# A fused MetaFormer block on one core: all pipeline steps written out, and the last two groups' outputs moved to buffers and stores of their own

## The chip, the cores and the metric

The kernel runs on one core of one Trainium2 chip. The metric is the device time of one execution in microseconds (us). TensorE is called PE, VectorE DVE, ScalarE ACT, GpSimd POOL and SyncE SP, as in the profile. Three executions of the kernel before took 2049.29, 2049.61 and 2052.06 us, median 2049.61 us.

## The reference, cut to what matters

The input x has shape (4, 128, 128, 128): 4 images, 128 channels, 128*128 pixels. Each pixel is a token with 128 channels. Everything is done per token, in float32:

```
t0  = norm(x) * g0 + b0                      # two norms folded into one
t1  = t0 + silu(norm(t0)*g1 + b1) @ W_out    # "att"
w   = (norm(t1)*g2 + b2) @ W_whiten
t   = t1 + sigmoid(w @ W_recep) * (relu(w @ W_key)**2 @ W_value)
x1  = x + 2 * t                              # the block is applied to the image and to its
                                             # transpose and both are added: the same result twice
p   = softmax(norm(x1) @ router_w + router_b), the top 2 of 8 experts, rescaled
out = x1 + sum over the 2 chosen experts of p_e * (norm(x1) @ expert_w[e] + expert_b[e])
```

## The kernel before

The tokens are cut into GROUPS = 128 groups of 512 (four tiles of 128). The kernel is a software pipeline written out by hand: in step s every engine works on several groups at once, on group s+2 (load and transpose of x), s (t0), s-1 (att, t1), s-2 (key, receptance), s-3 (value, x1), s-4 (router and experts) and, behind that, on the sums over the experts of groups s-5 and s-6 and the output of group s-7. There are GROUPS + DEPTH = 135 steps, 0 to 134. Each engine has its own instruction stream made by its own function step(s, q); they meet only at semaphores.

run_steps (L314) lays the steps out. Steps 0 to 8 (FIRST_LOOPED = 9) are straight-line code. Steps 9 to 124 are 29 rounds of a hardware loop whose body is four steps (UNROLL = 4). Steps 125 to 134 are straight-line code again. In the loop the values that semaphores are compared with come from registers.

The sum over the eight experts is not done by a compute engine for groups 0 to 124 in full: POOL issues accumulating DMAs (SBUF to SBUF, with an add). For one group these are, in the order of the code, halves (1024 KB, L954 through add_halves(.., 4, halves_added)), quarters (512 KB), experts (256 KB) and the addition of x1 (256 KB, L958), and for another group the addition of x to t1 (256 KB, L958, semaphore carried_ready). So each step issues 2.25 MB of such DMAs, five of them, and POOL waits for the earlier ones in front of the later ones: the short instructions on a tile named paced (L968, L980, L1010) stand behind these waits and show them. L980 stands behind the landing of the quarters, L1010 behind the landing of the experts' and halves' DMAs, L968 behind DVE's weighting of the group before (L903).

Two places tie these DMAs to the other engines. turn_x on DVE (L763) transposes x of group s+2 into the slot that group s-2 had, and waits for carried_ready of group s-2, whose DMA POOL issues right behind L980 in the same step. And DVE's transpose of a finished group into y_out (L913) waits for y_sum_ready. SP then stores the group as four DMAs of 64 KB (L357).

The last three groups are summed differently. For group 125 DVE adds the halves. Groups 126 and 127 (direct(g)) are summed by PE: turn_sum (L413) transposes the weighted terms tile by tile in SUM_ORDER and accumulates them in PSUM, tile 1 being the one that ACT weights (L667), with nine terms, tiles 0 and 2 being half summed by DVE (L809), with five terms, and tile 3 with nine. PE does this in steps 131 and 132. ACT copies the sums out of PSUM into y_out only in steps 133 and 134 (L651), behind waits for last_y_turned and for the store that used the same one of y_out's two slots; SP stores each as one DMA of 256 KB (L353).

Of the kernel before, what the change touches and what calls it, by code (L numbers as in the profile page):

```python
# [31 lines left out]
P = 128  # L32
TILES = 4
TOKENS = TILES * P
SLOTS = 2
UNROLL = 4
ACT = mybir.ActivationFunctionType
# [5 lines left out]
EPS_CHANNEL = 1e-6  # L43
EPS = 1e-5
DEPTH = 7
FIRST_LOOPED = 9

X, T0, T1, X1 = range(4)
# [11 lines left out]

ATT_FIRST = (2, 3)

SUM_ORDER = (0, 2, 1, 3)

def metaformer_layer(
# [25 lines left out]
    PER_IMAGE = H * W // TOKENS  # L93
    GROUPS = B * PER_IMAGE
# [3 lines left out]
    QUADS = P // BLOCK  # L98
    assert C == P and H * W % TOKENS == 0 and HALF * P == TOKENS and HB == 4 and E == 8

    ROUNDS = (GROUPS - 3 - FIRST_LOOPED) // UNROLL
    last_looped = FIRST_LOOPED + ROUNDS * UNROLL

    x_groups = x.rearrange("b c h w -> b c (h w)").rearrange("b c (n t) -> c b n t", t=TOKENS)
    out_groups = out.rearrange("b c h w -> b c (h w)").rearrange("b c (n t) -> c b n t", t=TOKENS)

    with ExitStack() as ctx:
        def sb(name, shape, dt=F32):
            return ctx.enter_context(nc.sbuf_tensor(name, shape, dt))  # L110
# [9 lines left out]
        turn_a, att, value, turn_b = bank[0], bank[1], bank[5], bank[7]  # L120
# [72 lines left out]
        paced = sb("paced", [P, 3, UNROLL])  # L193
        warmed = sb("warmed", [P, 1])
        y_out = sb("y_out", [P, SLOTS, TOKENS])

# [10 lines left out]
        y_stored = [sem(f"y_stored{i}") for i in range(SLOTS)]  # L209
# [43 lines left out]
        def direct(g):  # L253

            return isinstance(g, int) and g >= GROUPS - 2

        def count(g, per=1, extra=0):

            return (g + 1) * per + extra

        def live(g):

            return 0 <= g < GROUPS if isinstance(g, int) else True
# [20 lines left out]
        def quad(t, i):  # L284

            return t[i * BLOCK:(i + 1) * BLOCK, :].rearrange("r (j n) -> r j n", j=QUADS)

        def quad_of(groups, g, i):

            image = groups[:, g // PER_IMAGE, g % PER_IMAGE, :]  # L290
            return image[:, i * P:(i + 1) * P].rearrange("(j r) n -> r j n", r=BLOCK)
# [6 lines left out]

            return t[:].rearrange("c (t j r) -> c j t r", t=TILES, j=QUADS)[:, j]

        def lasts(place):

            return sum(direct(i) for i in range(place + 1))

        def y_count(place):

            return place + 1 - lasts(place) if isinstance(place, int) else count(place)

        def statistics_rows(s):

            rows = [row for row, g in ((X, s + 1), (T0, s), (T1, s - 1)) if live(g)]
# [2 lines left out]
        def run_steps(eng, step, prepare={}):  # L314

            for s in range(FIRST_LOOPED):
                if s in prepare:
                    prepare[s]()
                step(s, s % UNROLL)  # L320
            with nc.Fori(0, ROUNDS, engines=(eng.engine,), hint_back_edge=True, head_slot={eng.engine: 0}) as turn:
                for i in range(UNROLL):
                    step(turn * UNROLL + FIRST_LOOPED + i, (FIRST_LOOPED + i) % UNROLL)
            for s in range(last_looped, GROUPS + DEPTH):
                step(s, s % UNROLL)

        block = ctx.enter_context(nc.Block())
# [2 lines left out]
        @block.sync  # L330
        def _(sp):
            def load_x(g, k):
                wait_for(sp, x_tok_ready, g - 2)
                for i in range(QUADS):
                    sp.dma_start(quad(x_in[:, k, :], i), quad_of(x_groups, g, i)).then_inc(x_loaded[k], 16)

            load_x(0, 0)
            sp.dma_start(ident[:], identity).then_inc(ident_loaded, 16)
            load_x(1, 1)  # L340

            def step(s, q):
                k = q % SLOTS

                if live(s + 3):
                    load_x(s + 3, 1 - k)

                place = s - 7
                if live(place):
                    g = place  # L350
                    if direct(g):
                        sp.wait_ge(last_y_ready, lasts(place))
                        sp.dma_start(out_groups[:, g // PER_IMAGE, g % PER_IMAGE, :], y_out[:, 1 - k, :]).then_inc(last_y_stored, 16)  # L353
                    else:
                        sp.wait_ge(y_ready, y_count(place))
                        for i in range(QUADS):
                            sp.dma_start(quad_of(out_groups, g, i), quad(y_out[:, 1 - k, :], i)).then_inc(y_stored[1 - k], 16)  # L357

            load_x(2, 0)

            run_steps(sp, step)

            for k in range(SLOTS):
                sp.wait_ge(y_stored[k], 64 * ((GROUPS + 1 - k) // 2 - 1))
            sp.wait_ge(last_y_stored, 32)
# [195 lines left out]
        def _(act):  # L561
# [10 lines left out]
            def step(s, q):  # L572
                k = q % SLOTS

                g = s - 4
# [68 lines left out]
                    wait_for(act, gated_kv_ready, g - 1)  # L644
                    act.activation(gate_tanh[:], turn_a[:], ACT.Tanh, scale=0.5).then_inc(gate_ready, 1)

                place = s - 7
                if live(place) and direct(place):
                    act.wait_ge(last_y_turned, lasts(place))
                    act.wait_ge(y_stored[1 - k], load_count(place - 2, 1 - k))  # L650
                    act.activation(y_out[:, 1 - k, :].rearrange("c (i t a) -> c t i a", i=QUADS, t=TILES),  # L651
                                   (turn_a, turn_b)[lasts(place) - 1].rearrange("c (t i a) -> c t i a", i=QUADS, t=TILES), ACT.Copy).then_inc(last_y_ready, 1)

                g = s - 3
                if live(g):
# [370 lines left out]
def load_count(g, k):  # L1026

    return (g // 2 + 1) * 64 if isinstance(g, int) else (g - k + 2) * 32
# [29 lines left out]
```

## Time and profile before

| what | us |
|---|---|
| runs, median (lowest to highest) | 2049.61 (2049.29 to 2052.06) |
| the profiled execution, its own time | 2052.11 |
| its span in the trace | 2050.3 |
| PE busy | 2023.1 (99% of the span) |
| DVE busy | 1910.1 (93%) |
| ACT busy | 1841.3 (90%) |
| POOL busy | 1120.7 (55%) |

The profiled execution took 1.8 us more than its span, and 2.5 us more than the median run. The busy columns are shares of the whole span. The granted clock of TensorE was full in all 40 slices. The DMA engines were nine tenths busy or more in 36 of 40 slices and moved 178 GB/s in the mean. In the rows further down a line of the timeline has, in this order, the start in us from the beginning of the span, the time in us, the engine, the source line, the operation, output <- input and the count; in square brackets the idle time of the engine before it and what ended that. "issue" means that the engine waited for nothing that the profile shows.

### The profile page before, as it was taken

How to read it: one execution, taken by the hardware profiler on the slowest of the kernel's cores; microseconds unless marked ns; L12 is line 12 of the kernel's file. 1: busy time of each engine (PE TensorE's matmuls, PEld its weight loads, DVE VectorE, ACT ScalarE, POOL GpSimd, SP SyncE). 2: the span in 40 equal slices, each digit the busy share in tenths (PEclk: the TensorE clock that was granted, in tenths of full speed). 3: DMA queues.
4: the chain of work that ended last, by engine and by line, in shares of the span. 5: the costliest groups of instructions: out<-in, count | busy, mean ns of one | idle time of the engine just before them, and what ended most of it. 6: DMA issues, size and time to landing. Idle time of an engine off the chain costs nothing.

```text
span 2050.3 us, 49316 instructions
## 1 busy us (share of the span) xinstructions
PE 2023.1 (99%) x13464; PEld 1764.7 (86%) x13464; DVE 1910.1 (93%) x6170; ACT 1841.3 (90%) x4484; POOL 1120.7 (55%) x1553
## 2 busy tenths in 40 slices
PE   7999999999999999999999999999999999999998
PEld 6888888888888888888888888888888888888887
DVE  6899999999999999999999999999999999999977
ACT  4899999999999999999999999999999999999885
POOL 2355555555555556555555555555555555555553
PEclk9999999999999999999999999999999999999999
DMA  3499999999999999999999999999999999999987
GB/s 75 88 180 189 189 180 188 187 183 185 189 185 182 188 187 180 191 187 182 184 188 187 180 190 185 181 187 189 184 184 188 187 180 191 184 184 186 186 160 137
DMA packets 240792, 365.83 MB, mean 178 GB/s; under 512 B 27251, under 2 KB 159603, under 8 KB 224756
## 3 DMA queue, kind: packets, MB, share of 16 engines
q0 software_dynamic: 90864, 296.79, 75.9%
q1 hardware_dynamic: 146736, 67.24, 14.7%
q10 hardware_dynamic: 3156, 1.39, 0.3%
q8 instruction: 15, 0.25, 0.0%
q14 instruction: 21, 0.17, 0.0%
HBM read 35.01 MB, written 33.55 MB: 33 GB/s over the span
## 4 chain that ended last, share of the span: by engine, by line
PE 94%; DMA 3%; ACT 1%; issue 1%; POOL 1%; DVE 1%; SPq 0%; DVEq 0%; POOLq 0%; ACTq 0%
PE psum L443 21%; PE psum L374 17%; PE psum L373 17%; PE psum L372 17%; PE psum L408 9%; PE psum L510 6%; PE psum L525 5%; DMA weighted<-weighted 2%; PE psum L465 2%; PE psum L380 1%; ACT z L568 0%; POOL rstd L1000 0%; DMA ident<-in_identity 0%; ACT weighted L667 0%; DVE weighted L903 0%
## 5 line engine op out<-in xcount | busy, mean ns | idle before, releaser
L903 DVE TENSOR_TENSOR weighted<-psum,gates 128x1024 f32<-128x1024 f32 x384 | 465.1, 1212 | 42.5 <-PE psum L374 30.6
L443 PE MATMUL psum<-wvalue,squared 128*128 128x128 f32 x4096 | 500.9, 276 | 1.3 <-ACT squared L634 1.3
L443 PEld LDWEIGHTS psum<-wvalue,squared 128*128 128x128 f32 x4096 | 479.3, 192 | 1.5 <-ACT squared L634 1.5
L568 ACT ACTIVATE z<-t,shift,rstd 128x128 f32<-128x128 f32 x1024 | 424.3, 507 | 16.0 <-POOL shift L1003 12.8
L372 PE MATMUL psum<-exp_hi,z_hi 128*128 128x512 f32 x1024 | 414.7, 405 | 1.0 <-DVE weighted L903 1.0
L954 POOL DMA_DIRECT2D weighted<-weighted x377 | 405.9, 1077 | 4.5 <-issue 4.4
L374 PE MATMUL psum<-exp_hi,z_lo 128*128 128x512 f32 x1024 | 404.9, 395 | 0.0
L373 PE MATMUL psum<-exp_lo,z_hi 128*128 128x512 f32 x1024 | 403.7, 394 | 0.0
L1000 POOL TENSOR_TENSOR rstd<-var_eps,minus_half 128x12 f32<-128x12 f32 (+1 forms) x129 | 290.1, 2249 | 160.0 <-DVE var_eps L757 160.0
L629 ACT ACTIVATE relu<-psum 128x512 f32<-128x512 f32 x512 | 304.4, 595 | 19.2 <-PE psum L374 7.3
L634 ACT ACTIVATE squared<-relu 128x512 f32<-128x512 f32 x512 | 308.3, 631 | 0.0
L667 ACT ACTIVATE weighted<-psum,gates 128x128 f32<-128x128 f32 x1024 | 278.7, 382 | 28.8 <-PE psum L374 26.8
L980 POOL TENSOR_TENSOR paced<-minus_half 128x1 f32<-128x1 f32 x132 | 43.8, 333 | 387.4 <-DMA weighted<-weighted 378.1
L408 PE MATMUL psum<-ident,z 128*128 128x128 f32 x1536 | 239.0, 278 | 9.1 <-ACT z L568 8.3
L374 PEld LDWEIGHTS psum<-exp_hi,z_lo 128*128 128x128 f32 x1024 | 192.9, 188 | 44.8
L372 PEld LDWEIGHTS psum<-exp_hi,z_hi 128*128 128x128 f32 x1024 | 193.4, 189 | 41.5 <-DVE weighted L903 1.7
L373 PEld LDWEIGHTS psum<-exp_lo,z_hi 128*128 128x128 f32 x1024 | 193.4, 189 | 39.3
L408 PEld LDWEIGHTS psum<-ident,z 128*128 128x128 f32 x1536 | 178.9, 142 | 52.6 <-issue 26.1
L568 ACT ACTIVATE z<-x,shift,rstd 128x128 f32<-128x128 f32 x512 | 211.3, 500 | 3.1 <-POOL shift L992 3.1
L372 PE MATMUL psum<-z_hi,mix_hi 128*128 128x512 f32 x512 | 212.9, 416 | 0.0
L990 POOL TENSOR_TENSOR rstd<-var_eps,minus_half 128x4 f32<-128x4 f32 x128 | 134.8, 1053 | 138.9 <-DVE var_eps L757 138.8
L373 PE MATMUL psum<-z_lo,mix_hi 128*128 128x512 f32 x512 | 202.6, 396 | 0.0
(99 smaller groups left out, 3724.1 us busy)
## 6 DMA issues: line engine op xcount, KB each, us to landing
weighted<-weighted POOLq DMA_DIRECT2D x125, 1024.0 KB, 8.8
weighted<-weighted POOLq DMA_DIRECT2D x126, 512.0 KB, 6.1
x_in<-in_x SPq DMA_DIRECT2D x512, 64.0 KB, 3.2
t<-x_tok POOLq DMA_DIRECT2D x128, 256.0 KB, 5.9
weighted<-weighted POOLq DMA_DIRECT2D x126, 256.0 KB, 6.6
weighted<-x POOLq DMA_DIRECT2D x126, 256.0 KB, 3.8
out<-y_out SPq DMA_DIRECT2D x504, 64.0 KB, 1.7
raw_exp<-in_expert_w ACTq DMA_DIRECT2D x1, 512.0 KB
```

The source lines that it names most:

```text
L372: pe.matmul(dst, lhs_hi, rhs_hi, start=True, stop=False)
L373: pe.matmul(dst, lhs_hi, rhs_lo, start=False, stop=False)
L374: return pe.matmul(dst, lhs_lo, rhs_hi, start=False, stop=True)
L408: last = pe.transpose(dst[:, i * P:(i + 1) * P], src_tile(i), ident[:])
L443: last = pe.matmul(value[:, t * C:(t + 1) * C], squared[:, j, t * P:(t + 1) * P], wvalue[:, j, :], start=(j == 0), stop=(j == HB - 1))
L568: last = act.activation(dst[:, t, :], src[:, t, :], ACT.Identity, bias=shift[:, row, t:t + 1], scale=rstd[:, row, t:t + 1])
L629: act.activation(relu[:, j, :], hidden[j][:], ACT.Relu).then_inc(relu_ready, 1)
L634: act.activation(squared[:, j - 1, :], relu[:, j - 1, :], ACT.Square).then_inc(squared_ready, 1)
L667: last = act.activation(weighted[:, q, e, t * C:(t + 1) * C], expert_pairs[t % PAIRS][:, e * C:(e + 1) * C], ACT.Copy, scale=gates[:, t, e ...
L903: dve.tensor_tensor(weighted[:, q, :, t * C:(t + 1) * C], expert_pairs[t % PAIRS].rearrange("p (e c) -> p e c", e=E), gates[:, t, :].unsqu ...
L954: pool.dma_start(weighted[:, slot, 0:n].rearrange("p e t -> p (e t)"), weighted[:, slot, n:2 * n].rearrange("p e t -> p (e t)"), accum_op= ...
L1000: pool.tensor_tensor(rstd[:, lo:hi], var_eps[:, lo:hi], minus_half[:, 0:hi - lo], ALU.pow).then_inc(rstd_t_ready, 1)
```

## The change

run_steps loses the loop: all 135 steps are straight-line code on every engine. SUM_ORDER becomes (0, 1, 2, 3). A new SBUF tile last_y holds the outputs of groups 126 and 127. ACT copies each from PSUM in the step in which PE sums it (131, 132), waits for its own copy, and issues the 256 KB store itself. The wait for the slot of y_out and SP's stores of these two groups are gone, and the helpers lasts and y_count with them.

```diff
@@ -43,7 +43,6 @@
 EPS_CHANNEL = 1e-6
 EPS = 1e-5
 DEPTH = 7
-FIRST_LOOPED = 9
 
 
 X, T0, T1, X1 = range(4)
@@ -61,7 +60,7 @@
 
 ATT_FIRST = (2, 3)
 
-SUM_ORDER = (0, 2, 1, 3)
+SUM_ORDER = (0, 1, 2, 3)
 
 
 def metaformer_layer(
@@ -99,8 +98,6 @@
     assert C == P and H * W % TOKENS == 0 and HALF * P == TOKENS and HB == 4 and E == 8
 
 
-    ROUNDS = (GROUPS - 3 - FIRST_LOOPED) // UNROLL
-    last_looped = FIRST_LOOPED + ROUNDS * UNROLL
 
     x_groups = x.rearrange("b c h w -> b c (h w)").rearrange("b c (n t) -> c b n t", t=TOKENS)
     out_groups = out.rearrange("b c h w -> b c (h w)").rearrange("b c (n t) -> c b n t", t=TOKENS)
@@ -193,6 +190,7 @@
         paced = sb("paced", [P, 3, UNROLL])
         warmed = sb("warmed", [P, 1])
         y_out = sb("y_out", [P, SLOTS, TOKENS])
+        last_y = sb("last_y", [P, 2, TOKENS])
 
 
 
@@ -298,14 +296,6 @@
 
             return t[:].rearrange("c (t j r) -> c j t r", t=TILES, j=QUADS)[:, j]
 
-        def lasts(place):
-
-            return sum(direct(i) for i in range(place + 1))
-
-        def y_count(place):
-
-            return place + 1 - lasts(place) if isinstance(place, int) else count(place)
-
         def statistics_rows(s):
 
             rows = [row for row, g in ((X, s + 1), (T0, s), (T1, s - 1)) if live(g)]
@@ -314,14 +304,9 @@
         def run_steps(eng, step, prepare={}):
 
 
-            for s in range(FIRST_LOOPED):
+            for s in range(GROUPS + DEPTH):
                 if s in prepare:
                     prepare[s]()
-                step(s, s % UNROLL)
-            with nc.Fori(0, ROUNDS, engines=(eng.engine,), hint_back_edge=True, head_slot={eng.engine: 0}) as turn:
-                for i in range(UNROLL):
-                    step(turn * UNROLL + FIRST_LOOPED + i, (FIRST_LOOPED + i) % UNROLL)
-            for s in range(last_looped, GROUPS + DEPTH):
                 step(s, s % UNROLL)
 
         block = ctx.enter_context(nc.Block())
@@ -346,15 +331,10 @@
                     load_x(s + 3, 1 - k)
 
                 place = s - 7
-                if live(place):
-                    g = place
-                    if direct(g):
-                        sp.wait_ge(last_y_ready, lasts(place))
-                        sp.dma_start(out_groups[:, g // PER_IMAGE, g % PER_IMAGE, :], y_out[:, 1 - k, :]).then_inc(last_y_stored, 16)
-                    else:
-                        sp.wait_ge(y_ready, y_count(place))
-                        for i in range(QUADS):
-                            sp.dma_start(quad_of(out_groups, g, i), quad(y_out[:, 1 - k, :], i)).then_inc(y_stored[1 - k], 16)
+                if live(place) and not direct(place):
+                    sp.wait_ge(y_ready, count(place))
+                    for i in range(QUADS):
+                        sp.dma_start(quad_of(out_groups, place, i), quad(y_out[:, 1 - k, :], i)).then_inc(y_stored[1 - k], 16)
 
             load_x(2, 0)
 
@@ -644,12 +624,14 @@
                     wait_for(act, gated_kv_ready, g - 1)
                     act.activation(gate_tanh[:], turn_a[:], ACT.Tanh, scale=0.5).then_inc(gate_ready, 1)
 
-                place = s - 7
-                if live(place) and direct(place):
-                    act.wait_ge(last_y_turned, lasts(place))
-                    act.wait_ge(y_stored[1 - k], load_count(place - 2, 1 - k))
-                    act.activation(y_out[:, 1 - k, :].rearrange("c (i t a) -> c t i a", i=QUADS, t=TILES),
-                                   (turn_a, turn_b)[lasts(place) - 1].rearrange("c (t i a) -> c t i a", i=QUADS, t=TILES), ACT.Copy).then_inc(last_y_ready, 1)
+                g = s - 5
+                if direct(g) and live(g):
+                    n = g - GROUPS + 2
+                    act.wait_ge(last_y_turned, n + 1)
+                    act.activation(last_y[:, n, :].rearrange("c (i t a) -> c t i a", i=QUADS, t=TILES),
+                                   (turn_a, turn_b)[n].rearrange("c (t i a) -> c t i a", i=QUADS, t=TILES), ACT.Copy).then_inc(last_y_ready, 1)
+                    act.wait_ge(last_y_ready, n + 1)
+                    act.dma_start(out_groups[:, g // PER_IMAGE, g % PER_IMAGE, :], last_y[:, n, :]).then_inc(last_y_stored, 16)
 
                 g = s - 3
                 if live(g):
```

## Rows read from the trace of the kernel before

**Rows 1.** The page: busy time (share of the span); one DMA issue, us to landing.
```profile
PE 2023.1 (99%) x13464; PEld 1764.7 (86%) x13464; DVE 1910.1 (93%) x6170; ACT 1841.3 (90%) x4484; POOL 1120.7 (55%) x1553
t<-x_tok POOLq DMA_DIRECT2D x128, 256.0 KB, 5.9
```

**Rows 2.** Timeline of ACT: the gate (L645), once per step, steps 5, 8, 13, 124 to 126.
```profile
83.90 0.60 ACT L645 ACTIVATE gate_tanh<-psum 128x512 f32<-128x512 f32 x1
...
130.54 0.60 ACT L645 ACTIVATE gate_tanh<-psum 128x512 f32<-128x512 f32 x1
...
208.50 0.60 ACT L645 ACTIVATE gate_tanh<-psum 128x512 f32<-128x512 f32 x1
...
1934.18 0.60 ACT L645 ACTIVATE gate_tanh<-psum 128x512 f32<-128x512 f32 x1
...
1950.87 0.61 ACT L645 ACTIVATE gate_tanh<-psum 128x512 f32<-128x512 f32 x1
...
1969.08 0.60 ACT L645 ACTIVATE gate_tanh<-psum 128x512 f32<-128x512 f32 x1
```

**Rows 3.** Timeline of ACT behind the loop's end.
```profile
1961.67 1.65 ACT L568 ACTIVATE z<-t,shift,rstd 128x128 f32<-128x128 f32 x4 [3.22 <-issue]
```

**Rows 4.** DMA queues, 131 to 193 us (packets, MB, share), one transfer's us to landing.
```profile
q8 instruction: 4, 0.07, 0.5%
q14 instruction: 6, 0.05, 0.2%
weighted<-weighted POOLq DMA_DIRECT2D x4, 1024.0 KB, 10.2
```

**Rows 5.** The same view, 199 to 1948 us.
```profile
q8 instruction: 1, 0.02, 0.0%
weighted<-weighted POOLq DMA_DIRECT2D x113, 1024.0 KB, 8.8
```

**Rows 6.** Timeline of POOL: L980, once per step; the issue for t in step 124.
```profile
125.18 0.18 POOL L980 TENSOR_TENSOR paced<-minus_half 128x1 f32<-128x1 f32 x1 [2.36 <-DMA weighted<-weighted]
...
158.39 0.18 POOL L980 TENSOR_TENSOR paced<-minus_half 128x1 f32<-128x1 f32 x1 [4.65 <-DMA weighted<-weighted]
...
174.18 0.18 POOL L980 TENSOR_TENSOR paced<-minus_half 128x1 f32<-128x1 f32 x1 [4.78 <-DMA weighted<-weighted]
...
219.09 0.67 POOL L980 TENSOR_TENSOR paced<-minus_half 128x1 f32<-128x1 f32 x1 [3.10 <-DMA weighted<-weighted]
...
1929.49 0.88 POOL L958 DMA_DIRECT2D t<-x_tok  x1 [0.24 <-issue]
```

**Rows 7.** Timeline of DVE: turn_x (L763), the last of three waits for POOL's DMA; step 124.
```profile
180.25 0.71 DVE L763 STREAM_TRANSPOSE x_tok<-x_in 128x512 f32<-128x512 f32 x1 [0.86 <-DMA t<-x_tok]
...
1936.32 0.69 DVE L763 STREAM_TRANSPOSE x_tok<-x_in 128x512 f32<-128x512 f32 x1
```

**Rows 8.** Timeline of PE in steps 131 and 132.
```profile
2032.91 1.09 PE L421 MATMUL psum<-ident,weighted 128*128 128x128 f32 x8
...
2042.29 0.63 PE L421 MATMUL psum<-ident,weighted 128*128 128x128 f32 x4 [0.48 <-DVE weighted L809]
...
2044.71 0.27 PE L421 MATMUL psum<-ident,x 128*128 128x128 f32 x1
```

**Rows 9.** Timeline of ACT and SP at the end, and of ACT's first load.
```profile
2038.56 2.18 ACT L667 ACTIVATE weighted<-psum,gates 128x128 f32<-128x128 f32 x8 [1.87 <-DVE y_out L913]
...
2047.11 0.60 ACT L651 ACTIVATE y_out<-psum 128x512 f32<-128x512 f32 x1 [3.68 <-DMA out<-y_out]
...
2047.73 0.35 SPq L353 DMA_DIRECT2D out<-y_out  x1
...
0.74 0.42 ACTq L563 DMA_DIRECT2D g_row<-in_ln_g  x1
```

**Rows 10.** Timeline of DVE at the end; SP's stores of 256 KB, us to landing.
```profile
2042.06 1.22 DVE L903 TENSOR_TENSOR weighted<-psum,gates 128x1024 f32<-128x1024 f32 x1
...
DMA to landing us min/median/max: 2.1/2.1/2.1
```

## The prediction

> **What bounds the kernel now.** I read the page first: PE is busy for 99% of the span [rows 1], so anything that doesn't delay PE or shorten the two ends is free. Then I took one ACT instruction that runs once per step, the gate, as a clock. Between step 13 and step 124 it goes from 208.50 to 1934.18 us: 111 steps of 15.55 us each, and the straight-line steps 5 to 8 take (130.54 - 83.90)/3 = 15.55 us as well [rows 2]. So loop and straight-line code cost PE the same per step. Where the loop ends they don't: step 124 to 125 takes 16.69 us and 125 to 126 takes 18.21 us, 1.14 and 2.66 us too many [rows 2]. Part of this is visible as a stall of ACT of 3.22 us with no releaser, in front of the next group's normalisation [rows 3].
>
> The queue table gives the other half. In 131 to 193 us (steps 8 to 11, straight-line code and the first pass of the loop, which has to be fetched too) there is instruction traffic: 0.5% and 0.2% of 16 engines' time [rows 4]. In 199 to 1948 us, 1749 us, there is one packet on q8 [rows 5]. So once the loop's body has been read, the instructions are not fetched again; and the 28 back edges behind it cost nothing, since every step stays at 15.55 us.
>
> The third thing to see is the DMA chain, POOL's accumulating transfers. The transfer of 1024 KB lands after 8.8 us in the loop [rows 5], but after 10.2 us in 131 to 193 us [rows 4]. L980 marks this chain, once per step. It goes from 125.18 to 174.18 us in three steps, 16.33 us per step, while PE's step was 15.55; then, with the fetches over, from 174.18 to 219.09 in three steps, 14.97 us per step [rows 6]. So with instruction fetches the chain was slower than PE and fell behind by 0.78 us per step, and without them it was faster and caught up. In the loop it runs ahead with a small margin: the transfer that DVE's turn_x waits for is issued at 1929.49 [rows 6], lands after a median of 5.9 us, about 1935.4, and turn_x starts at 1936.32 [rows 7]: 0.9 us to spare. In the straight-line stretch that margin was used up: turn_x waited three times, the last for 0.86 us [rows 7].
>
> **The change, part by part.**
>
> *Loop exit.* The two late steps go, for there is no exit any more: 1.14 + 2.66 = 3.8 us [rows 2]. PE lost them outright (the steps behind do not catch up), so they come back in full, if nothing else is late there. Bounds: 0 (if whatever stopped ACT comes elsewhere in the straight code) to 3.8 us. I take 3.8.
>
> *Loop instructions.* Register operations and branches on the engines' own queues: no step in the loop is longer than one outside it [rows 2]. I take 0; what hides them is PE's own work. Bound from both sides: the two step times agree within 0.01 us, over 112 steps about 1 us either way.
>
> *Instruction fetches.* Steps 13 to 124, 112 of them, are now fetched. How much per step? In 131 to 193 us 0.7% of 16 engines over 62 us is 6.9 us of packet time in four steps, 1.7 us per step [rows 4]. Spread over 16 engines this would be 0.1 us of a step. But the transfers are waited for as a whole, so one slow engine among 16 delays the landing, and this is what the 10.2 against 8.8 us shows [rows 4, 5]. From L980: with fetches 16.33 us per step over three steps, 15.79 us over the last of them (158.39 to 174.18), when turn_x was already waiting and the chain ran at its own pace; without, 14.97 [rows 6]. Only what is above PE's 15.55 us costs. Lower end: 0, if the lateness was a transient of the filling pipeline (the stores of y begin in step 7). Upper end: 16.33 - 15.55 = 0.78 us per step, 87 us in 112 steps. I take 15.8 us, nearest to the last interval, which is the one with the pipeline full and the coupling closed: +0.25 us per step, 112 * 0.25 = +28 us.
>
> The Trainium skill speaks against this: "Runtime: NRT & Kernel Launch", section "Instruction fetch mechanics", says that a sequencer streams its instructions in 16 KiB blocks with a DMA queue of its own, that crossing a block is mostly hidden, and that a taken branch outside the window stalls, which is why full unrolling is preferred. By that rule the fetches would cost nothing and the loop's back edges would have been the price. The trace disagrees in its second half, since the back edges show no late step and no fetch; whether the first half holds beside DMA engines that are nine tenths busy is the rival below.
>
> *The order of PE's sums.* With order 0, 1, 2, 3 in step 131 PE reaches tile 1 after tile 0 and waits for ACT until 2032.91, as before [rows 8], but tile 2, five terms, now comes behind it instead of ahead: 0.57 us later for all that follows (a five-term tile took from 2042.29 to 2042.86), through router, gates and DVE's last weighting. In step 132 the order gains: tile 2 waited 0.48 us for DVE [rows 8] while tile 1 was ready, and the last tile's start is then set by DVE's last weighting, done at 2042.06 + 1.22 = 2043.28 [rows 10], against the 2043.84 at which it started. Gain 0.5 us. I take 0 for both together; bounds -0.5 and +0.6.
>
> *The outputs of the last two groups.* PE's last sum ends at 2044.71 + 0.27 = 2044.98 [rows 8], but the copy starts at 2047.11, having waited 3.68 us for the store in y_out's slot [rows 9]. With a buffer of its own it starts at about 2045.05: 2.06 us gained. Copy 0.60, issue and landing 2.1 stay, with ACT's queue in SP's place (ACT's issue took 0.42 us, SP's 0.35) [rows 9, 10], 0.07 us lost. I take 2.0. What is late next: the store of group 125, whose transpose DVE makes behind its last weighting, done about 2043.9; four issues of about 0.45 us by SP, landing about 2047.1 to 2047.7, against the new last landing of about 2047.9. Close, but not later. In step 131 ACT gains a copy (0.60 us), a wait for it and an issue (0.42 us) ahead of its weighting of tile 1. ACT is idle there for 1.87 us before 2038.56, so about 1.1 us fit; behind it wait PE's tile 1 and nothing else. The store of 126 adds 256 KB while POOL's last additions run; up to 1.4 us on y_out of group 125 (256 KB at the 178 GB/s of the page). Bounds of this part: 0.6 (that delay decides) to 2.1 us.
>
> *Sum.* -3.8 + 0 + 28 + 0 - 2.0 = +22 us. On the profiled execution's 2052.11 us (span 2050.3 and 1.8 around it) this gives 2074.3; that execution was 2.5 us above the median. On the median of 2049.61 us it gives 2072 us, which I take.
>
> **The rivals.**
>
> *The fetches are hidden (the other side).* Place: the DMA chain between L980 and turn_x. It decides if the chain's own step with fetches stays under 15.55 us, which spares the 0.9 us margin. For: 15.55 us per PE step through steps 5 to 8; only one step (11 to 12, 15.76 us) was late at all; the filling pipeline may explain the lag. Against: the lag shrank just when the fetches stopped, and 10.2 us against 8.8 for the same transfer. Time: 2049.61 - 5.8 = 2043.8 us, 0.28% faster. By the skill's rule this is the outcome.
>
> *The chain runs at its full lag.* 16.33 us per step: +87 - 6 = 2131 us. For: the mean of three steps. Against: they hold 2.4 us of fetches each and the start of y's stores, more than the average step would.
>
> *Break-even.* The chain's step is 15.6: 112 * 0.05 = 5.6 us pays for both ends, 2049 us. It needs the fetches to take a third of what the last interval showed.
>
> *The change doesn't do what it says:* ACT's copy is moved but group 125's store ends last. Then the end gives 0.6 instead of 2.0 us, 1.4 us on whichever case.
>
> **How the numbers follow.** Forecast (chain at 15.7 to 15.95 us, 2060 to 2090 us; likeliest 2072): 0.50. Above 2090, with the full lag: 0.10. Break-even and a little above, 2045.5 to 2060: 0.15, of which 0.12 lies within 0.2% (4.1 us, about what this kernel's runs can tell from no change). Hidden, below 2045.5: 0.25. That gives faster 0.25, same 0.12, slower 0.63. The range that holds 8 in 10 reaches from the hidden case to the upper end of the forecast's own: 2043 to 2091 us. The likeliest case alone: 2060 to 2090.
>
> **What would show it.** Right: instruction packets on q8 and q14 through the whole span, some 110 more on q8; the 1024 KB transfer landing near 10 us instead of 8.8; L980 and the gate both at about 15.8 us per step; waits of DVE at turn_x for t<-x_tok, some tenths in most steps, and PE idle or its step longer. No 3.22 us stall of ACT near 1950. ACT's last copy within 0.1 us of PE's last sum. Wrong: gate steps of 15.55 us with the fetches there and turn_x without waits; then the time is near 2044. Also wrong in part: steps at 15.8 us with another releaser, such as an engine that sits idle with "issue" because its own instructions are late.

## The result, and the profile after

The changed kernel takes 2045.97 us (median of 12 runs, 2043.55 to 2047.58) against 2049.97 us for the kernel before (12 runs, 2046.57 to 2052.06): ratio 0.9978, 95% interval 0.997 to 0.9987. It is faster by 4.0 us or 0.2%. The forecast was 2072 us and slower, so its direction was wrong. (The wide range, 2043 to 2091 us, held both directions and so holds the result too.) What came out is, by its mechanism, the rival "the fetches are hidden", which stood at 2043.8 us with a chance of 0.25; the time lies 2.2 us above that, just beyond the 2045.5 us up to which the prediction counted it.

The profiled execution of the changed kernel took 2043.71 us. Its span is 2041.9 us. From its page, against [rows 1, 4, 5]; the line of a queue has its packets, MB and share of 16 engines:

```profile
q8 instruction: 109, 1.79, 0.3%
q14 instruction: 127, 1.04, 0.1%
...
weighted<-weighted POOLq DMA_DIRECT2D x125, 1024.0 KB, 9.0
```

The fetches are there: 109 packets on q8, 94 more than the 15 on the page of the kernel before (some 110 more were forecast). Their predicted effect is not: the 1024 KB transfer lands after a median of 9.0 us, not near 10, and the span is 8.4 us shorter. The gate of ACT, the clock used in [rows 2], is now L625 (all lines behind the loop moved up by about 20). Timeline of ACT, steps 3, 4, 13, then 21, 22, 24, 25, then 124, 125, 126:

```profile
52.51 0.60 ACT L625 ACTIVATE gate_tanh<-psum 128x512 f32<-128x512 f32 x1
65.57 0.60 ACT L625 ACTIVATE gate_tanh<-psum 128x512 f32<-128x512 f32 x1
...
205.31 0.60 ACT L625 ACTIVATE gate_tanh<-psum 128x512 f32<-128x512 f32 x1
...
329.69 0.60 ACT L625 ACTIVATE gate_tanh<-psum 128x512 f32<-128x512 f32 x1
345.68 0.60 ACT L625 ACTIVATE gate_tanh<-psum 128x512 f32<-128x512 f32 x1
...
376.77 0.60 ACT L625 ACTIVATE gate_tanh<-psum 128x512 f32<-128x512 f32 x1
392.32 0.60 ACT L625 ACTIVATE gate_tanh<-psum 128x512 f32<-128x512 f32 x1
...
1931.90 0.60 ACT L625 ACTIVATE gate_tanh<-psum 128x512 f32<-128x512 f32 x1
1947.45 0.60 ACT L625 ACTIVATE gate_tanh<-psum 128x512 f32<-128x512 f32 x1
1963.00 0.60 ACT L625 ACTIVATE gate_tanh<-psum 128x512 f32<-128x512 f32 x1
```

Steps 13 to 124 take 1726.59 us, 15.555 each; before it was 1725.68 [rows 2]. So 111 fetched steps cost 0.9 us more in this profile, not 28. That 0.9 us sits in six single late steps; 21 to 22, 15.99 us, is the largest. Two more profiles of written-out steps, loop_off_only and order_mix below, take 1727.14 and 1728.04 us for the same steps, so 0.9 to 2.4 us is what three profiles show. Steps 125 and 126 take 15.55 us each.

The 8.4 us of the two profiles, from gate to gate: to the first gate -0.4; steps 3 to 13 -2.8; 13 to 124 +0.9; 125 and 126 -3.8; behind the gate of 126 -2.3 (1969.08 to 2050.3 [rows 2] against 1963.00 to 2041.9). Of the -2.8, 2.4 is the one step from 3 to 4. It is 13.06 us above, and was 15.43:

```profile
52.95 0.60 ACT L645 ACTIVATE gate_tanh<-psum 128x512 f32<-128x512 f32 x1
68.38 0.60 ACT L645 ACTIVATE gate_tanh<-psum 128x512 f32<-128x512 f32 x1
```

The view by windows says why (start:end, length, PE busy with its count, granted clock, DMA share, GB/s), here of the kernel before:

```profile
54.00:61.00 7.00, 5.87 (x30) 0.53 0.22 37
```

and here of the changed kernel:

```profile
54.00:61.00 7.00, 6.31 (x55) 1.00 0.22 37
```

In that profile of the kernel before, TensorE had idled and was then granted 0.53 of full speed over these 7 us, almost all of it at the lower level of 1.2 GHz; in the profile after it stayed at 2.4 GHz. PE's idle time ahead of it was the same (3.47 and 3.45 us). The code of steps 3 and 4 is the same in the two kernels, and kernels with the loop have the quick step in other profiles (13.05 us in slot_only, hint_only and no_hint), so I don't count these 2.4 us for the change; the medians differ by 4.0 us, not by 8.4.

### The profile page after: what moved, and what is told of

Its sections match the earlier page's. It is cut to its first block, busy times and chain, and to the rows that moved or that the text cites. A ratio compares the mean times of both kernels' runs of the same rounds, so it can differ in the third digit from the quotient of the medians.

```text
span 2041.9 us, 44399 instructions
## 1 busy us (share of the span) xinstructions
PE 2020.1 (99%) x13464; PEld 1761.1 (86%) x13464; DVE 1907.4 (93%) x6170; ACT 1833.7 (90%) x4484; POOL 1115.7 (55%) x1553
## 3 DMA queue, kind: packets, MB, share of 16 engines
q14 instruction: 127, 1.04, 0.1%
## 4 chain that ended last, share of the span: by engine, by line
PE 90%; DMA 7%; POOL 1%; ACT 1%; DVE 1%; issue 1%; SPq 0%; POOLq 0%; DVEq 0%; ACTq 0%
PE psum L423 20%; PE psum L352 16%; PE psum L354 16%; PE psum L353 16%; PE psum L388 8%; DMA weighted<-weighted 6%; PE psum L490 5%; PE psum L505 5%; PE psum L445 2%; PE psum L360 1%; DMA t<-x_tok 0%; PE psum L401 0%; POOL weighted L940 0%; ACT z L548 0%; POOL rstd L982 0%
## 5 line engine op out<-in xcount | busy, mean ns | idle before, releaser
L548 ACT ACTIVATE z<-t,shift,rstd 128x128 f32<-128x128 f32 x1024 | 430.4, 534 | 12.9 <-POOL shift L985 12.9
L962 POOL TENSOR_TENSOR paced<-minus_half 128x1 f32<-128x1 f32 x132 | 34.4, 262 | 376.9 <-DMA weighted<-weighted 367.6
L354 PE MATMUL psum<-z_hi,mix_lo 128*128 128x512 f32 x512 | 202.4, 395 | 0.0
```

Of the source, the lines that this page charges most:

```text
L354: return pe.matmul(dst, lhs_lo, rhs_hi, start=False, stop=True)
L548: last = act.activation(dst[:, t, :], src[:, t, :], ACT.Identity, bias=shift[:, row, t:t + 1], scale=rstd[:, row, t:t + 1])
```

## The experiments

The kernels were timed in three sets of four, each beside the kernel before, whose medians there were 2050.07, 2050.61 and 2050.34 us. Ratios are against it. Times of different sets are not compared closer than that.

**The parts alone.** loop_off_only is the kernel before with run_steps written out, end_only the kernel before with last_y and ACT's stores (SUM_ORDER left at 0, 2, 1, 3), order_mix the changed kernel with the old order for group 126 alone.

```diff
 # loop_off_only
-            for s in range(FIRST_LOOPED):
+            for s in range(GROUPS + DEPTH):
...
 # order_mix
-                for n, i in enumerate(SUM_ORDER):
+                for n, i in enumerate((0, 2, 1, 3) if g == GROUPS - 2 else SUM_ORDER):
```

> Only the loop is written out; the end is that of before. Theory A (leaving the loop cost 3.8 us, and the fetches delay the DMA chain inside a step without adding up from step to step): -3.8 us for the exit and +0.5 to +1.5 us for single late steps, so -2.3 to -3.3 us. The gate steps are 15.55 us but for a few. The lag of L980 behind the gate swings between 10.0 and 12.1 us with a period of some 7 steps. Rival B (the gain of the change is in its end): -0.5 to +1 us here.

> The loop and SUM_ORDER (0, 2, 1, 3) stay; only the outputs of groups 126 and 127 get their own buffer, with copy and store by ACT. Theory A (the prediction's terms for the ends are right): -2.0 us against before, with a range of 0.6 to 2.4; the last ACT copy starts within 0.1 us of PE's last matmul; the two late steps behind the loop stay, 3.8 us together. Rival B (most of the gain of the whole change comes from here): -3 us or more.

> The changed kernel, with the order (0, 2, 1, 3) for group 126 and (0, 1, 2, 3) for group 127. Theory A (tile 2 behind tile 1 costs the router, and with it the last weighting, 0.5 us in step 131, while the new order gains 0.5 us in step 132): the stretch from step 131's sums to the end is 0.5 us shorter than in the changed kernel, so -0.5 us against it. Rival B (another wait takes its place): no difference over 0.1 us in that stretch. The times of whole runs scatter by more than this; the trace has to tell.

| | median us | ratio | 95% |
|---|---|---|---|
| loop_off_only | 2048.17 | 0.9991 | 0.9982 to 1.0 |
| end_only | 2048.49 | 0.9992 | 0.9983 to 1.0001 |
| order_mix | 2045.76 | 0.9984 | 0.9975 to 0.9993 |

Each half gives a little under 2 us (1.9 and 1.6), and the two add up to the 4.0 within the scatter. Each by itself is at the edge of what can be told from nothing. loop_off_only gained less than the 2.3 to 3.3 us that were expected: in its profile the two steps behind the gate of 124 take 31.45 us, 3.45 less than before, and steps 13 to 124 take 1.5 us more, with 46 waits at turn_x. end_only is inside its range. It keeps the loop, and with it the stall of ACT at the exit, 3.21 us as in [rows 3]. order_mix is not to be told from the changed kernel; its trace is taken up in the next section.

**Is the late exit owed to the exit?** two_exits makes two loops of 14 rounds, with steps 65 to 68 straight between them.

```diff
+                looped(FIRST_LOOPED, 14)
+                for s in range(65, 69):
+                    step(s, s % UNROLL)
+                looped(69, 14)
```

> The loop of before is cut in two: steps 9 to 64 looped, 65 to 68 straight-line, 69 to 124 looped; the computation is the same. Theory A (each exit from a loop costs what the first does, through instructions that are fetched only when the engine has run out of them): a late stretch of 1 to 4 us behind step 64 as well, +2 to +4 us against before, and instruction packets around both exits. Rival B (the late steps at 124 to 126 come from the end of the loads of x or from the draining pipeline, not from the exit): within 0.5 us of before, with steps 65 to 68 at 15.55 us.

2056.44 us, ratio 1.003 [1.0021, 1.004]: 6.4 us slower than before, where 2 to 4 were expected. Timeline of ACT, gates of steps 64 to 67, and the stall between them:

```profile
999.00 0.60 ACT L651 ACTIVATE gate_tanh<-psum 128x512 f32<-128x512 f32 x1
1016.22 0.60 ACT L651 ACTIVATE gate_tanh<-psum 128x512 f32<-128x512 f32 x1
...
1027.17 1.65 ACT L574 ACTIVATE z<-t,shift,rstd 128x128 f32<-128x128 f32 x4 [3.37 <-issue]
...
1035.68 0.60 ACT L651 ACTIVATE gate_tanh<-psum 128x512 f32<-128x512 f32 x1
1051.67 0.60 ACT L651 ACTIVATE gate_tanh<-psum 128x512 f32<-128x512 f32 x1
```

The steps take 17.22, 19.46 and 15.99 us, 6.0 us above three normal ones. The stall of [rows 3] came back in the middle of the run, 3.37 against 3.22 us, so it belongs to leaving a loop and not to the drain. Not all of the 6.0 us is the stall: PE idled, its granted clock then fell to the lower level, and it was busy for the whole of these 3.4 us (start:end, length, PE busy with its count, granted clock, DMA share, GB/s):

```profile
1029.90:1033.30 3.40, 3.40 (x10) 0.50 1.04 186
```

The exit of end_only has such a stretch too, and costs 4.9 us over three steps; that of the kernel before has none, and costs 3.8.

**What in the loop makes its exit late?** The loop has two attributes, a hint for the back edge and a slot for the loop's head. Three kernels, each the kernel before with one line changed:

```diff
-            with nc.Fori(0, ROUNDS, engines=(eng.engine,), hint_back_edge=True, head_slot={eng.engine: 0}) as turn:
+            with nc.Fori(0, ROUNDS, engines=(eng.engine,), hint_back_edge=False) as turn:                             # no_hint
+            with nc.Fori(0, ROUNDS, engines=(eng.engine,), hint_back_edge=False, head_slot={eng.engine: 0}) as turn:  # slot_only
+            with nc.Fori(0, ROUNDS, engines=(eng.engine,), hint_back_edge=True) as turn:                              # hint_only
```

> The kernel before with its loop as it is, but without the prefetch hint for the back edge and without the loop's head placed at the beginning of a fetch block. Theory A (the body lies in the engines' instruction memory, so the back edges cost nothing either way): within 1 us of before, and the exit costs the same 3.8 us. 
> The kernel before with the loop's head placed as before but without the hint. Theory A (the hint makes the exit late): steps 125 and 126 at 15.55 us, no instruction stalls. Rival B (the placement does): 3 to 5 us late at 125 and 126 as before.

> The kernel before with the hint for the back edge but without the loop's head placed at a block's beginning. In no_hint, with neither, the steps behind the loop were on time. 
| | median us | ratio | 95% |
|---|---|---|---|
| no_hint | 2048.6 | 0.9989 | 0.9979 to 0.9998 |
| slot_only | 2047.2 | 0.9984 | 0.9975 to 0.9993 |
| hint_only | 2051.43 | 1.0005 | 0.9996 to 1.0014 |

Timeline of ACT at the exit, gates of 124, 125 and 126, of slot_only:

```profile
1931.33 0.60 ACT L645 ACTIVATE gate_tanh<-psum 128x512 f32<-128x512 f32 x1
1946.87 0.60 ACT L645 ACTIVATE gate_tanh<-psum 128x512 f32<-128x512 f32 x1
1962.42 0.60 ACT L645 ACTIVATE gate_tanh<-psum 128x512 f32<-128x512 f32 x1
```

and of hint_only:

```profile
1931.96 0.60 ACT L645 ACTIVATE gate_tanh<-psum 128x512 f32<-128x512 f32 x1
1947.51 0.60 ACT L645 ACTIVATE gate_tanh<-psum 128x512 f32<-128x512 f32 x1
1965.29 0.60 ACT L645 ACTIVATE gate_tanh<-psum 128x512 f32<-128x512 f32 x1 [2.13 <-issue]
```

Without the hint the exit costs nothing: 15.54 and 15.55 us, and no "issue" stall. With it, 17.78 us, behind an ACT that waited 2.13 us for nothing visible (the next step gives 0.5 us of that back). no_hint leaves its loop at 15.55 and 15.55 us as well, where I had expected the exit to cost as much as before; that expectation was wrong, and the 3 to 5 us for hint_only were too much (2.2). The first pass over the loop's body is late too: from the gate of step 10 to that of 13 it is 47.71 us in no_hint and 47.62 in hint_only, 1.1 and 1.0 above three normal steps, against 46.98 and 46.86, 0.3 and 0.2 above, in slot_only and the kernel before, which have the slot (but 0.6 in end_only, which has it as well). The back edges are free in all of them: steps 13 to 124 take 1725.64 to 1725.68 us in each of the four. So the 3.8 us that the exit loses are the price of the hint, not of the loop, and slot_only, one word changed, is 3.1 us faster than the kernel before, where the whole change gains 4.0. How the hint makes the exit late no run shows.

**Where a fetch falls in the step.** In the changed kernel 94 packets on q8 fall in the 111 steps from 13 to 124, so a packet's place moves through the step. In the next two kernels PE gets waits for semaphores that were met long ago, 76 in the code of a step, which come out as 39 more instructions. With them there is one packet in each step, at a fixed place. More such waits in steps 6 to 9 set the place: 104 per step (216 more instructions in all) in locked_late, 54 (116 instructions) in locked_early.

```diff
+            def fill(total, c):
+                for semaphore, value in met[:total * (c + 1) // CHUNKS - total * c // CHUNKS]:
+                    pe.wait_ge(semaphore, value)
...
+                        if 6 <= s < 10:
+                            fill(AHEAD, c)
+                        elif 10 <= s < 125:
+                            fill(FILL, c)
```

> The changed kernel with waits on PE's queue for semaphores that were met long ago: 39 more instructions per step in steps 10 to 124, so that PE runs through exactly 256 in a step, one instruction packet on q8 per step, always at the same place of the step; 216 more in steps 6 to 9 place it about 8 us behind the gate, where the lag of L980 was largest in the changed kernel. Theory A (a fetch moves the DMA chain inside a step, but the chain has its own pace well under 15.5 us and the delay doesn't add up): the lag stands at 11.5 to 12.5 us in every step, DVE waits at turn_x in most of them, and the gate step is 15.55 to 15.65 us: 0 to +10 us. Rival B (the prediction's: the chain's own step with a fetch is 15.8 us, and the changed kernel escaped because its packets swept through the step): the gate step is 15.8 us in all 115 steps, +28 us.

> The same as locked_late with 116 instead of 216 more instructions in steps 6 to 9, so that the packet of q8 falls at another place of the step, about 14 us behind the gate, where the lag was smallest. Theory A: the lag stands at 10.0 to 10.6 us in every step, no or few waits at turn_x, gate steps of 15.55 us; the time is that of the changed kernel or 1 us below. Rival B (each fetch costs, wherever it falls): the same time as locked_late. If both lie above the changed kernel by the same amount and DVE has no waits at turn_x, it is the 39 instructions on PE's queue.

| | median us | ratio | 95% |
|---|---|---|---|
| locked_late | 2044.22 | 0.9973 | 0.9961 to 0.9985 |
| locked_early | 2062.46 | 1.0056 | 1.0041 to 1.0071 |

locked_late, gates of 13 and 124 in the timeline of ACT:

```profile
205.02 0.60 ACT L640 ACTIVATE gate_tanh<-psum 128x512 f32<-128x512 f32 x1
...
1930.48 0.60 ACT L640 ACTIVATE gate_tanh<-psum 128x512 f32<-128x512 f32 x1
```

its queues in 1936.5 to 1939.5 us, which hold the only q8 packet of this step:

```profile
q8 instruction: 1, 0.02, 2.4%
```

its waits of turn_x (waits of DVE, 100 to 1940 us: total, times, longest), and the landing of the transfer that turn_x waits for (200 to 1940 us, median):

```profile
DVE x_tok L760 <- DMA t<-x_tok: 13.4, 31, 0.9
...
t<-x_tok POOLq DMA_DIRECT2D x112, 256.0 KB, 5.6
```

The same views of locked_early, the queues in 1951.0 to 1952.5 us:

```profile
209.16 0.60 ACT L640 ACTIVATE gate_tanh<-psum 128x512 f32<-128x512 f32 x1
...
1951.33 0.60 ACT L640 ACTIVATE gate_tanh<-psum 128x512 f32<-128x512 f32 x1
```

```profile
q8 instruction: 1, 0.02, 4.9%
```

```profile
DVE x_tok L760 <- DMA t<-x_tok: 85.8, 116, 1.2
...
t<-x_tok POOLq DMA_DIRECT2D x111, 256.0 KB, 7.2
```

Both fetch one packet per step between these gates. With the packet 5.9 to 8.2 us behind the gate a step takes (1930.48 - 205.02)/111 = 15.545 us; with it up to 0.6 us behind the gate it takes 15.695. The number of fetches is the same, their place makes 18 us. This settles the main question: a fetch in each step doesn't force 15.8 us on the DMA chain, as the prediction had it. It also shows that the forecast's mechanism exists: at the bad place the transfer for t lands after 7.2 us instead of 5.6, and the delay reaches PE through turn_x, which waits 116 times instead of 31. I had the two places the wrong way round. I expected locked_late to be the one that costs, if any, with waits in most steps, and locked_early to cost nothing, with its packet 14 us behind the gate. The packet fell just behind the gate. The marker of the chain (L977) stands 11.6 us behind the gate in locked_late and 10.9 in locked_early, in the median, so its lag alone doesn't tell what PE pays.

**Is turn_x the path?** deep_x_tok gives x_tok a fifth slot, so that turn_x waits for a group one step older. early_deep has the same edit on top of locked_early, deep_mix on top of order_mix.

```diff
-        x_tok = sb("x_tok", [P, UNROLL, TILES, C])
+        x_tok = sb("x_tok", [P, X_SLOTS, TILES, C])          # X_SLOTS = 5
...
-                wait_for(dve, carried_ready, g - UNROLL, 16)
+                wait_carried(dve, g - X_SLOTS)               # two alternating semaphores
```

> The changed kernel with five slots of x_tok instead of four and carried_ready as two semaphores in turn, so that turn_x on DVE waits for the DMA of a step ago. Theory A (the single late steps of the changed kernel, 0.8 us in its profile and 1.4 to 2.5 in two others, come from turn_x waiting for a delayed DMA): no waits of DVE at turn_x for t<-x_tok, no gate step over 15.6 us, -1 to -2 us against the changed kernel. Rival B (they come from another wait): as many late steps as before.

> locked_early (one instruction packet of PE per step, at 0.1 to 0.5 us behind the gate, 15.69 us per step) with the five slots of x_tok of deep_x_tok. Theory A (turn_x's wait for the DMA of t is the whole path by which the fetches reach PE): no waits at turn_x for t<-x_tok, gate steps of 15.53 to 15.55 us, so about 2043 to 2046 us, 17 us below locked_early. Rival B (the DMA chain is itself slower than PE with the packet at this place): the steps stay at 15.6 us or more behind another wait, 2055 us or more.

> deep_x_tok with the order (0, 2, 1, 3) for group 126 and (0, 1, 2, 3) for group 127. Theory A (both orders' gains add to that of the fifth slot): the stretch from the last gate to the end is 0.5 us shorter than the 32.65 us of deep_x_tok, and the time 0.5 us below its 2043.5. Rival B (another wait takes its place in step 131): within 0.1 us of that stretch. The times alone can't tell; the traces have to.

| | median us | ratio | 95% |
|---|---|---|---|
| deep_x_tok | 2043.47 | 0.9969 | 0.9957 to 0.9981 |
| early_deep | 2051.34 | 1.0011 | 0.9999 to 1.0022 |
| deep_mix | 2045.0 | 0.9971 | 0.9959 to 0.9984 |

deep_x_tok has no wait of DVE for t<-x_tok and no late step. Its gates of 13 and 124:

```profile
205.41 0.60 ACT L631 ACTIVATE gate_tanh<-psum 128x512 f32<-128x512 f32 x1
...
1928.87 0.60 ACT L631 ACTIVATE gate_tanh<-psum 128x512 f32<-128x512 f32 x1
```

15.527 us per step, where the kernel before had 15.547 and the changed one 15.555. With 7.1 us off the kernel before (3.9 to 8.8 by the interval) it has the lowest median of this study; locked_late and deep_mix are not to be told from it. Against the changed kernel it gains about 2.5 us, but they were timed in different sets, and the intervals overlap.

Only a part of that is the slot's: the six late steps, 1 us. The pace of 15.527 us comes without a fifth slot too. end_only, with four slots and the loop, has it from gate 13 to gate 124:

```profile
207.18 0.60 ACT L641 ACTIVATE gate_tanh<-psum 128x512 f32<-128x512 f32 x1
...
1930.65 0.60 ACT L641 ACTIVATE gate_tanh<-psum 128x512 f32<-128x512 f32 x1
```

The changed kernel has it up to step 14 and 15.547 in most steps behind that, and early_deep, with five slots, has 15.547. So there are two paces, 2.2 us apart over 111 steps, and what chooses between them is open. How much of deep_x_tok's gain is the slot's is open with it.

In early_deep the fifth slot takes back 11 us of locked_early's 12 over the kernel before. It came out between its two expectations. The late steps are gone, up to step 115; then they come again without a wait of turn_x. Gates of 13, 115 and 126:

```profile
208.45 0.60 ACT L646 ACTIVATE gate_tanh<-psum 128x512 f32<-128x512 f32 x1
...
1794.21 0.60 ACT L646 ACTIVATE gate_tanh<-psum 128x512 f32<-128x512 f32 x1
...
1966.78 0.60 ACT L646 ACTIVATE gate_tanh<-psum 128x512 f32<-128x512 f32 x1
```

and POOL's wait for the experts' and halves' transfers (100 to 1940 us; 71.2 us in the changed kernel):

```profile
POOL paced L1013 <- DMA weighted<-weighted: 237.4, 116, 3.4
```

102 steps of 15.547 us, then 11 steps of 15.69. Meanwhile the DMA chain falls behind little by little: its marker, L983, stands 11.9 us behind the gate in step 84 (1324.17) and 12.8 behind it in step 115 (1807.04), 15.58 us per step. So with the packet at this place the chain's own pace is a few hundredths slower than PE. When the lag is used up it reaches PE by another path, through POOL's own queue: POOL computes the shift of the next normalisation behind its wait for these transfers, and ACT's normalisation waits for that shift (waits of ACT, 1794 to 1967 us):

```profile
ACT z L569 <- POOL shift L995: 4.7, 11, 0.9
```

That is one wait in each of these 11 steps; from 100 to 1790 us there were three, 0.7 us together. This kernel's runs scatter from 2049.13 to 2059.61 us.

## Why the prediction was wrong

**Instruction fetches, +0.25 us per step, +28 us: this is the step that failed.** Measured: +0.9 us between gates 13 and 124 in the profile, and up to +2.4 in two others. All it rests on is 15.79 us for the last of three intervals of L980 [rows 6], read as the chain's own pace with fetches. The same marker in the changed kernel (L962, timeline of POOL), steps 24 and 25:

```profile
388.89 0.18 POOL L962 TENSOR_TENSOR paced<-minus_half 128x1 f32<-128x1 f32 x1 [4.29 <-DMA weighted<-weighted]
402.32 0.18 POOL L962 TENSOR_TENSOR paced<-minus_half 128x1 f32<-128x1 f32 x1 [2.17 <-DMA weighted<-weighted]
```

The chain went from one to the other in 13.43 us, while the gates are 15.55 apart. It stood 12.12 us behind the gate and one step later 10.00. A packet on q8 at 386.7 us had held it up; the next came at 407.2, behind the marker of the next step. So a fetch delays the marker inside a step by up to 2 us, and the chain, faster than PE by itself, makes that up when the next packet falls elsewhere. The delay doesn't add up from step to step. Three intervals of a lag that swings by 2 us over some seven steps could not tell a pace. The 14.97 us "without fetches" of [rows 6] was a catching up of the same kind.

The stretch also held more than the average fetch. It contains the entry into the loop, where all six packets of q14 come within 4 us (134.7 to 138.1 us). In the changed kernel, which has no entry, the same three intervals of the marker take 15.85 us each and not 16.33, and its queues in 131 to 193 us are:

```profile
q8 instruction: 3, 0.05, 0.3%
...
weighted<-weighted POOLq DMA_DIRECT2D x4, 1024.0 KB, 8.9
```

So the other support, 10.2 against 8.8 us for the 1024 KB transfer [rows 4, 5], goes as well: in the same window, with three packets instead of four, it is 8.9. Over the whole run it is 9.0, 0.2 us above [rows 5] in the median. turn_x does wait more (waits of DVE, 100 to 1940 us), and the forecast had "some tenths in most steps":

```profile
DVE x_tok L745 <- DMA t<-x_tok: 15.9, 37, 1.1
```

37 times in 118 steps, where the kernel before had 3, and six steps of PE are late by more than 0.03 us. The other waits show no late step. locked_early shows that the sign of these waits was right and their price too high even for the worse of the two places tried: 116 waits of 85.8 us together go with 0.15 us per step more than in locked_late, and not 0.25. One sum of a rival doesn't come out either: the break-even case needs 0.05 us per step, which is a fifth of the 0.24 us that the last interval showed, not a third.

The Trainium skill, "Runtime: NRT & Kernel Launch", section "Instruction fetch mechanics", has the crossing of an instruction block mostly hidden. The trace agrees here, with 0.9 us for 94 packets; in locked_early 0.15 us of each is not hidden. The same section has a taken branch out of the window stall; in the loop's 28 back edges no such stall shows, with or without the hint.

**Loop exit, -3.8 us: right in size, for another reason.** From the gate of 124 to that of 126 it went from 34.90 to 31.10 us, 3.8 us back in full. The prediction took the exit itself as the cause; slot_only and no_hint leave their loops at full pace, so it is the hint. The median of loop_off_only moved by 1.9 us (0 to 3.7 by the interval), and its profile has 3.45 back at the exit and 1.5 lost in steps 13 to 124, which is 2.0.

**Loop instructions, 0: right.** Steps of 15.55 us with and without them.

**The order of the sums, 0: right within its bounds.** From ACT's last normalisation to the end of PE's last sum it is 15.92 us after and 15.82 before; the new order has 15.92 to 15.95 in five profiles, the old one 15.82 to 16.36 in seven. The two halves of the argument can be told apart in deep_mix, which differs from deep_x_tok in the order of group 126 alone. There this stretch takes 15.37 us (2023.55 to 2038.92), in deep_x_tok 15.95 (2019.05 to 2035.00): by this profile the old order for group 126 is 0.58 us quicker, as the 0.57 us of the prediction had it. order_mix, with the same edit, took 16.47 us over this stretch, part of it at the lower clock, so its profile bears out nothing, and the gain rests on one profile. The expectations for both kernels, 0.5 us off the end as a whole, were missed. From the last gate to the end of the span deep_mix took 34.98 us and not 0.5 less than the 32.65 of deep_x_tok, because the stretch ahead scatters more: ACT's last normalisation waited 5.13 us for POOL in deep_mix and 2.22 in deep_x_tok. The medians show no gain.

**The last two outputs, -2.0 us: 1.5 measured, with a collision in it that the prediction left out.** Timeline of PE and ACT at the end of the changed kernel:

```profile
2037.84 0.27 PE L401 MATMUL psum<-ident,x 128*128 128x128 f32 x1
...
2038.15 0.60 ACT L631 ACTIVATE last_y<-psum 128x512 f32<-128x512 f32 x1 [3.86 <-PE psum L401]
2038.78 0.39 ACTq L634 DMA_DIRECT2D out<-last_y  x1
```

and the last of its DMA issues:

```profile
out<-last_y ACTq DMA_DIRECT2D x1, 256.0 KB, 2.5
```

The copy starts 0.04 us behind PE's last sum (2038.11), where it took 2.13 before [rows 8, 9]: 2.09 us gained, as worked out. But the store then lands after 2.5 us and not after 2.1 [rows 10], because SP's four stores of group 125 are issued from 2037.50 to 2039.27, beside it. From PE's last sum to the span's end it went from 5.32 to 3.79 us, 1.5 gained. end_only is the check: there the last of SP's four stores is issued by 2042.87 us and ACT's begins at 2042.83, its store lands after 2.1 us, and the same stretch takes 3.24. The prediction called this "close, but not later"; the stores don't end later, they are under way at the same time. So the 0.4 us lost here is most of the 0.5 us that the new order was to gain in step 132.

The sum, with the fetches at 0.9 and the outputs at 1.5: -3.8 + 0.9 - 1.5 = -4.4, or -2.9 with the fetches at 2.4, against -4.0 (-2.7 to -6.1) in the medians.

## What to carry to other kernels

A chain beside the critical path that is faster than it by itself absorbed nearly all of a delay that came at a moving place. Judge such a chain by its pace over ten periods or more, not by the last rows of a filling pipeline, and ask how often the disturbance falls on the narrow place. Before a loop is written out for the stall at its end, look at its attributes: here the hint for the back edge made the stall, and dropping it kept the loop and gained 3.1 us where the whole change gained 4.0. One more buffer (x_tok's fifth slot) took away the path through turn_x, but not the chain's own lateness: with a packet at the bad place in every step that came out in the end through POOL's queue. A profile's pace can differ by more than the effect that is looked for, so compare it with kernels that lack the edit.

## What the runs showed of the hardware that I had not expected

- The hint for the back edge does nothing for the back edges here (15.55 us with and without it) and makes the exit late: 3.8 us in the kernel before and 2.2 in hint_only, both at the full clock; 4.9 in end_only and 6.0 in the middle exit of two_exits, where 3.4 us behind PE's idle time were at the lower clock.
- A packet on q8 is 1.82 MB / 111 = 16 KB in locked_late and takes about 1 us of one DMA engine. 39 more instructions per step brought 94 packets in 111 steps to 111, so a packet holds about 39/(1 - 94/111) = 255 of them. Packets on q14 are half as large (1.04 MB / 127).
- TensorE fell to its lower level at 54 to 61 us in the profile before and not in the one after, behind idle times of 3.47 and 3.45 us. The step from 3 to 4 takes 13.05 us without the fall, 14.6 in loop_off_only and end_only, where the fall is half as long, and 15.43 in the kernel before: up to 2.4 us, which is as much as a part of this change. order_mix has a granted clock of 0.78 in the mean of 2026 to 2032 us, around 2.94 us of idling.
- Where no step is late, a step takes 15.527 or 15.547 us, with the same matmuls on PE. deep_x_tok, deep_mix and end_only have the first from gate 13 to 124, the kernel before and three of its variants the second, and the changed kernel goes from the first to the second within its run. No run shows the cause.
